# The last routing work of a fused recurrence and expert layer, moved from ahead of the expert loop into its first slots

## The diff under test

- PE's `last()` keeps `turn_1` and `logits` of group 6 only; `turn_1(7)` goes into slot 1 of half 0's loop and `logits(7)` into slot 3. ACT's `last()` runs `norm_h(7)` ahead of `turned_1(6)`; `score(6)`, `turned_1(7)` and `score(7)` come after slots 1, 2 and 3 (`late`), and Silu's table is loaded after slot 0, with no load of Tanh's table.
- Group 7's transposes and logits are written to ps_tab in place of ps_x2T and ps_logit; PE's wait for the last Tanh moves from slot 2 to slot 4, ahead of the y matmuls.
- DVE takes the statistics of group 7's recurrence output right after step 7; `by_tile(7)` (the function that served group 0) adds and takes statistics tile by tile. `rows_cast(5)` goes behind `shift_h(7)`. The choice of group 6 is in slots 1 to 3, its rows in 5; group 7's in 4, 6 and 7. `positions(6)` and `positions(7)` are in PE's slots 5 and 7.
- Behind them everything else moves by up to four slots: half 1's tables to slots 9, 11, 13 and 14, `packed_rows`, `shares`, and `weights`, of which two parts share a slot in half 1's slots 18 to 23 where they did in 21 to 23.
- SP reads the step count and the first eight row numbers before it waits for padding and scatters.

```diff
@@ -61,6 +61,8 @@
+        turned_at = [ps_x2T] * (G - 1) + [ps_tab]
+        logit_at = [ps_logit] * (G - 1) + [ps_tab]
         rows_at = ps_pos[:, 2 * P:2 * P + (GT + 1) * E].rearrange("p (j e) -> p j e", e=E)
@@ -286,8 +288,6 @@
             def blocks(h, most_before):
-                sp.wait_ge(s_pad[h], 48)
-                sp.wait_ge(s_scat[h], 16 * TH[h] * K)
                 most = steps_value(sp, h)
@@ -303,6 +303,8 @@
                 rows = eight(row_of[h], 0, top)
+                sp.wait_ge(s_pad[h], 48)
+                sp.wait_ge(s_scat[h], 16 * TH[h] * K)
                 for u in range(SLOTS):
@@ -454,7 +456,7 @@
                 act.wait_ge(pe_logit, g + 1)
-                act.activation(th_all[:, g * GT:(g + 1) * GT, :].rearrange("p j e -> p (j e)"), ps_logit[:, 0:GT * E],
+                act.activation(th_all[:, g * GT:(g + 1) * GT, :].rearrange("p j e -> p (j e)"), logit_at[g][:, 0:GT * E],
                                ACT.Tanh, scale=0.5).then_inc(a_th, 1)
@@ -502,8 +504,8 @@
                 if routed(g) < GT:
-                    act.copy(xd[:, LEFT[half(g)].start * P:LEFT[half(g)].stop * P], ps_x2T[:, routed(g) * P:])
-                act.copy(xn2T[:], ps_x2T[:]).then_inc(a_x2T, 1)
+                    act.copy(xd[:, LEFT[half(g)].start * P:LEFT[half(g)].stop * P], turned_at[g][:, routed(g) * P:])
+                act.copy(xn2T[:], turned_at[g][:]).then_inc(a_x2T, 1)
@@ -539,13 +541,9 @@
                 std_h(G - 1)
+                norm_h(G - 1)
                 turned_1(G - 2)
-                norm_h(G - 1)
                 std_1(G - 1)
-                act.preload_act_table(ACT.Tanh)
-                score(G - 2)
-                turned_1(G - 1)
-                score(G - 1)
@@ -587,8 +585,19 @@
-            most = [steps_value(act, 0)]
-            act.preload_act_table(ACT.Silu)
+            def late(t):
+                if t == 0:
+                    act.preload_act_table(ACT.Silu)
+                    most.append(steps_value(act, 0))
+                if t == 1:
+                    score(G - 2)
+                if t == 2:
+                    turned_1(G - 1)
+                if t == 3:
+                    score(G - 1)
+            most = []
@@ -614,6 +623,8 @@
                     slot(h, t, t % BODY, stages(t))
+                    if h == 0:
+                        late(t)
                 with act.Fori(FIXED[h] // BODY - 1, most[h] + 2) as q:
@@ -706,6 +717,7 @@
                 dve.wait_ge(a_th, e + 1)
+                ge(dve, v_mask, e)
                 dve.scalar_tensor_tensor(out=biased[:, :, 0:E], in0=th_all[:, e * GT:(e + 1) * GT, :], scalar=0.5,
@@ -796,15 +808,16 @@
-            def first_1():
+            def by_tile(g):
                 for j in range(GT + 1):
+                    t = g * GT + j
                     if j < GT:
-                        dve.wait_ge(a_hn, j + 1)
-                        dve.tensor_tensor(tile(j), tile(j), hn[:, j, :], ALU.add).then_inc(v_x1, 1)
+                        dve.wait_ge(a_hn, t + 1)
+                        dve.tensor_tensor(tile(t), tile(t), hn[:, j, :], ALU.add).then_inc(v_x1, 1)
                     if j:
-                        dve.wait_ge(v_x1, j)
-                        ins = dve.bn_stats(st2[:, j - 1, :], tile(j - 1))
+                        dve.wait_ge(v_x1, t)
+                        ins = dve.bn_stats(st2[:, j - 1, :], tile(t - 1))
                 ins.then_inc(v_st2, 1)
@@ -888,21 +901,13 @@
                 norm_1(G - 2)
-                stats_h(G - 1)
-                spread_h(G - 1)
-                rows_cast(G - 3)
                 inverse_h(G - 1)
                 shift_h(G - 1)
-                add_h(G - 1)
-                stats_1(G - 1)
+                rows_cast(G - 3)
+                by_tile(G - 1)
                 spread_1(G - 1)
                 norm_1(G - 1)
-                best(G - 2)
-                take_out(G - 2)
-                chosen(G - 2)
-                rows(G - 2)
-                rows_cast(G - 2)
@@ -911,7 +916,7 @@
                 inverse_x(3)
-                first_1()
+                by_tile(0)
                 spread_1(0)
@@ -1053,6 +1058,9 @@
                 step(s)
+                if s == G - 1:
+                    stats_h(s)
+                    spread_h(s)
                 if s > GH:
@@ -1123,11 +1131,11 @@
-                if t == 3:
-                    rows(G - 1)
-                if t in (5, 7, 9):
-                    tables(1, (t - 5) // 2)
-                if t == 10:
+                if t in (5, 7):
+                    rows(G - 2 + (t - 5) // 2)
+                if t in (9, 11, 13):
+                    tables(1, (t - 9) // 2)
+                if t == 14:
                     tables(1, 3)
@@ -1135,8 +1143,8 @@
                         packed_rows(1, t + 1)
-                    elif t < 21:
-                        weights(t + 5)
+                    elif t < 18:
+                        weights(t + 2)
                     else:
@@ -1144,24 +1152,31 @@
                         owners_of()
-                elif t == 0:
+                elif t == 1:
+                    best(G - 2)
+                elif t == 2:
+                    take_out(G - 2)
+                elif t == 3:
+                    chosen(G - 2)
+                    packed_rows(0, 0)
+                elif t == 4:
                     best(G - 1)
-                elif t == 1:
+                elif t == 5:
+                    rows_cast(G - 2)
+                elif t == 6:
                     take_out(G - 1)
                     chosen(G - 1)
-                elif t == 2:
-                    packed_rows(0, 0)
-                elif t == 3:
+                elif t == 7:
                     rows_cast(G - 1)
                     scores_of(G - 1)
-                elif t < 10:
-                    packed_rows(0, t - 3)
-                elif t == 11:
+                elif 8 <= t < 14:
+                    packed_rows(0, t - 7)
+                elif t == 14:
                     shares()
-                elif t == 12:
+                elif t == 15:
                     packed_rows(1, 0)
-                elif t > 12:
-                    weights(t - 13)
+                elif t > 15:
+                    weights(t - 16)
@@ -1416,16 +1431,16 @@
                     pe.wait_ge(v_xn2, g * GT + j + 1)
-                    ins = pe.transpose(ps_x2T[:, j * P:(j + 1) * P], xn2_all[:, g * GT + j, :], ident[:])
+                    ins = pe.transpose(turned_at[g][:, j * P:(j + 1) * P], xn2_all[:, g * GT + j, :], ident[:])
                 ins.then_inc(pe_x2T, 1)
                 ge(pe, a_th, g)
-                if g:
+                if 0 < g < G - 1:
                     keep_on_in(ps_logit, 2)
                 for j in range(GT):
-                    ins = pe.matmul(ps_logit[:, j * E:(j + 1) * E], xn2T[:, j * P:(j + 1) * P], gateT[:],
+                    ins = pe.matmul(logit_at[g][:, j * E:(j + 1) * E], xn2T[:, j * P:(j + 1) * P], gateT[:],
                                     start=True, stop=True)
@@ -1449,8 +1464,6 @@
                 logits(G - 2)
-                turn_1(G - 1)
-                logits(G - 1)
@@ -1495,11 +1508,11 @@
-                if t == 3:
-                    positions(G - 1)
-                if t in (5, 7, 9):
-                    tables(1, (t - 5) // 2)
-                if t == 10:
+                if t in (5, 7):
+                    positions(G - 2 + (t - 5) // 2)
+                if t in (9, 11, 13):
+                    tables(1, (t - 9) // 2)
+                if t == 14:
                     tables(1, 3)
@@ -1523,8 +1536,6 @@
                     ins.then_inc(b_xT[h], 1)
-                    if h == 0 and isinstance(t, int) and t == 0:
-                        positions(G - 2)
                 if on[1]:
@@ -1532,12 +1543,13 @@
                     ins.then_inc(b_gu[h], 1)
+                if h == 0 and isinstance(t, int) and t == 1:
+                    turn_1(G - 1)
+                if h == 0 and isinstance(t, int) and t == 3:
+                    logits(G - 1)
                 if on[0]:
                 if on[2]:
-                    if h == 0 and isinstance(t, int) and t == 2:
-                        pe.wait_ge(a_th, G)
                     pe.wait_ge(b_act[h], t - 1)
@@ -1549,6 +1561,9 @@
                         ahead(t)
+                    if h == 0 and isinstance(t, int) and t == 4:
+                        pe.wait_ge(a_th, G)
                     if h and isinstance(t, int) and t in (4, 6):
```

## The program it belongs to

```python
x = x + layernorm(mixer(layernorm(x)))      # mixer: it, rt = sigmoid(x Wi'+bi), sigmoid(x Wr'+br)
                                            #   at = exp(-8 softplus(cap) rt), gx = sqrt(1-at^2) it x
                                            #   h = at h + gx, along the 256 tokens
x = x + layernorm(experts(layernorm(x)))
# experts: scores = sigmoid(x gate'), top 4 of scores + e_bias,
#   weights = the scores of the four over their sum,
#   out = sum over the four of  w * ( (silu(x w1[e]) * (x w3[e])) w2[e] )     96 wide inside
```

## Baseline

| | us |
|---|---|
| median of 3 runs | 349.63 |
| lowest and highest | 348.29 and 388.55 |
| span of the profiled execution | 348.4 |
| busy: PE, DVE, ACT, POOL | 272.0, 252.2, 217.5, 241.5 |

### One profiled run, no edit

The page is one execution under the profiler, slowest core; times in us unless marked ns, Lnnn a source line. Parts: engine busy times, 40 slices in busy tenths (PEclk is TensorE's granted clock), DMA queues, the critical chain, the costliest instruction groups (busy, mean ns, idle before and its releaser), DMA issues.

```text
span 348.4 us, 6419 instructions
## 1 busy us (share of the span) xinstructions
PE 272.0 (78%) x1412; PEld 201.0 (58%) x1413; DVE 252.2 (72%) x937; ACT 217.5 (62%) x538; POOL 241.5 (69%) x280
## 2 busy tenths in 40 slices
PE   4675575878755699999999899999999999988000
PEld 3233253645344599999878798888855555543000
DVE  3889788888896567787444579884466888869963
ACT  6848686888752545566554565555546666868751
POOL 3397777777777777777740377777777777777770
PEclk9986688567665569999999999999999999999655
DMA  4999999941112336677765599978542111224441
GB/s 109 318 303 287 276 271 283 289 131 48 48 51 68 107 119 196 202 213 226 217 191 143 157 237 285 257 198 222 157 119 53 53 53 46 53 54 114 120 116 50
DMA packets 85980, 56.09 MB, mean 161 GB/s; under 512 B 8352, under 2 KB 82368, under 8 KB 85952
## 3 DMA queue, kind: packets, MB, share of 16 engines
q1 hardware_dynamic: 58112, 31.11, 33.2%
q0 software_dynamic: 7168, 14.69, 14.8%
q10 hardware_dynamic: 20672, 9.97, 10.1%
HBM read 25.86 MB, written 29.88 MB: 160 GB/s over the span
## 4 chain that ended last, share of the span: by engine, by line
PE 56%; DVE 16%; ACT 9%; POOL 7%; issue 6%; DMA 3%; SPq 1%; ACTq 1%; POOLq 0%; DVEq 0%
PE bank L1531 13%; PE bank L1559 9%; POOL yk L402 7%; PE bank L1543 5%; PE bank L1524 4%; PE bank L1599 4%; PE bank L1591 4%; PE bank L1596 4%; PE bank L1395 3%; PE bank L1428 2%; PE bank L1412 2%; ACT hn L439 2%; DMA xb<-xs_dram 1%; DVE hT L845 1%; DVE left L721 1%
## 5 line engine op out<-in xcount | busy, mean ns | idle before, releaser
L402 POOL DMA_INDIRECT yk<-ys_dram,row_ys x112 | 109.0, 973 | 50.7 <-issue 30.2
L393 POOL DMA_INDIRECT xs_dram<-xn_all,row_xs x112 | 112.6, 1005 | 36.0 <-issue 33.9
L1531 PE MATMUL bank<-w,xbT 128*128 x304 | 64.7, 337 | 2.1 <-ACT xbT L599 2.1
L1067 DVE TENSOR_TENSOR act_a<-silu,bank 128x192 f32<-128x192 f32 x76 | 26.8, 353 | 34.7 <-ACT silu L602 33.8
L1531 PEld LDWEIGHTS bank<-w,xbT 128*128 128x128 f32 x304 | 49.1, 196 | 3.0 <-issue 2.7
L1559 PE MATMUL bank<-w2s,aT 96*128 x304 | 48.2, 281 | 0.1
L599 ACT COPY xbT<-bank 128x256 f32<-128x256 f32 x76 | 28.1, 372 | 30.2 <-PE bank L1524 27.8
L1559 PEld LDWEIGHTS bank<-w2s,aT 96*128 96x128 f32 x304 | 39.9, 191 | 2.2 <-issue 1.6
L602 ACT ACTIVATE silu<-bank 128x192 f32<-128x192 f32 x76 | 25.1, 330 | 23.9 <-PE bank L1531 23.2
L1076 DVE COPY yb<-bank 128x256 f32<-128x256 f32 x76 | 32.0, 422 | 7.0 <-PE bank L1559 5.9
L632 ACT ACTIVATE yk<-yk,wt_all 128x128 f32<-128x128 f32 x100 | 31.5, 389 | 3.7 <-DMA yk<-ys_dram,row_ys 3.7
(11 more groups left out here) (210 smaller groups left out, 495.1 us busy)
## 6 DMA issues: line engine op xcount, KB each, us to landing
xb<-xs_dram SPq DMA_DIRECT2D x152, 64.0 KB
ys_dram<-yb ACTq DMA_DIRECT2D x76, 128.0 KB
ys_dram<-zeros SPq DMA_DIRECT2D x2, 2560.0 KB, 15.2
xs_dram<-zeros SPq DMA_DIRECT2D x2, 2048.0 KB, 15.0
x_sb<-in_L_attn_x_dram SPq DMA_DIRECT2D x8, 256.0 KB, 5.4
xs_dram<-xn_all,row_xs POOLq DMA_INDIRECT x112
yk<-ys_dram,row_ys POOLq DMA_INDIRECT x112, 2.5
w2s<-in_L_ffn_w_dram SPq DMA_DIRECT2D x1, 1536.0 KB, 17.1
```

Of the source, the lines that this page charges most:

```text
L393: pool.indirect_dma_start(out=xs[h], out_offset=bass.IndirectOffsetOnAxis(ap=row_xs[:, j, k:k + 1], axis=0), in_=xn2_all[:, j, :], in_offs ...
L402: pool.indirect_dma_start(out=yk[h][:, j - h * TP, k, :], out_offset=None, in_=ys[h], in_offset=bass.IndirectOffsetOnAxis(ap=row_ys[:, j, ...
L1531: ins = pe.matmul(ps_gu[o][:, b * 2 * I:(b + 1) * 2 * I].rearrange("t (w a i) -> t w a i", w=2, a=1), xbT[:, o, b, :], w13[:, :, bass.ds(e ...
```

## Timing with the edit

Change in run time: -1.2%.

| | before | after |
|---|---|---|
| median, us | 350.92 of 4 runs | 344.76 of 4 runs |
| lowest and highest | 348.29 and 388.55 | 344.18 and 345.44 |
| span of the profiled execution | 348.4 | 343.4 |

The ratio is 0.9876, with a 95% interval of 0.9828 to 0.9925; the run of 388.55 is a disturbed one and is in no ratio. A second set, 12 runs against 16 of before, gave 345.53 against 349.16, a ratio of 0.9899 [0.9867, 0.9931]. At 349.6 us of before the first ratio is 4.3 us and the second 3.5. So the change makes the kernel faster by 2.4 to 4.6 us in the better measured set, by about 1%; the forecast had counted anything under 2% as no clear change.

A forecast was written before the change was run, and what follows sets the result against it. POOL's gathers bound the end, released by half 0's expert loop through the first gather. 7.4 won before slot 5 less 1.4 gives 6.0 us, 4.7 to 6.6 by the clock; 5.7 taken, so 343.9 us, range 341.9 to 347.2.

The forecast's parts named there:

- The mixer's tail: Before the loop: logits(6) starts at 110.75 instead of 110.05 and hands over at 112.7 for 111.96, 0.7 us lost.
- Slots 0 to 4 and the clock: Half 0's first slots: slot 5 starts at 122.05 for 129.44, 7.4 us won, with the clock rising at 117.
- Slots 5 to 15: Half 0's later slots: moved-in positions, the wait for mask(7) and shares lose 0.35 + 0.25 + 0.6 + 0.2 = 1.4 us.
- Half 1: Half 1's loop: paired weights cost at most 4 us, under 8.6 us of slack before its gathers, so nothing.
- The first gather: POOL's first gather, behind half 0's last stores, comes near 189.8 instead of 195.50, gathers still 1.25 us apart.
- the sum's base: Profiled span 348.4 less 5.7 is 342.7; the median run stands 1.2 us above the span, so 343.9.
- the step on SP: SP's first load: 1.8 us after the scatter wait shrink to about 0.2; without the edit PE waits a few tenths.
- The Tanh reloads: ACT: Silu's table lacks Tanh, so each score brings two loads, 5.1 us; gain 0.6, time 349.0; chance 0.03.
- DVE bounds the early slots: Slots 3 to 8 each wait some 0.5 us for act_a or yb; 2.7 us go, time 346.6; chance 0.17.
- Better than summed: Clock up at 114 and no loss at masks: 7.2 us won, 342.4 or less; chance 0.12.
- Nothing moves: First gather held by something other than the last store, or a gate binds: 349.6; chance 0.05.
- slower: Clock stays low behind small ACT gaps, 1.5 us more per slot; eight or nine such slots exceed 356.7; chance 0.03.

The follow-up runs named there:

- slots_alone: Changed kernel with group 7's statistics put back where they stood before, leaving the moves into the slots and SP's order: 345.81 us, ratio 0.9876 to before.
- before_no_gaps: Kernel before with unread transposes in PE's gaps up to slot 1, so the clock rises early: 348.54 us, ratio 0.9976 to before.
- mask_early: Changed kernel with DVE's take_out(7) moved from slot 6 to 5 and rows_cast(6) from slot 5 to behind chosen(7) in 6: 346.97 us in one run.
- h1_hold3: Changed kernel with 27 unread transposes on PE, 3 us, in slot 20 of half 1's loop: 346.90 us in a single run.
- h1_hold11: Changed kernel with 100 unread transposes on PE, 11 us, in slot 20 of half 1's loop: 351.22 us in a single run.
- after_again: The changed kernel itself, profiled a second time with nothing changed: 345.53 us.
- sp_order_undone: Changed kernel with SP's waits for padding and scatters back ahead of reading the step count and first eight row numbers: 346.85 us in one run.
- h0_hold3: Changed kernel with 27 unread transposes on PE, 3 us, in slot 20 of half 0's loop: 346.78 us in a single run.
- tanh_reloads: Changed kernel with Tanh's table loaded ahead of score(6) and score(7) and Silu's after each: 347.98 us, ratio 0.9954 to before.
- fill_ahead: Changed kernel with 7 and 6 unread transposes around turn_1(6) in PE's last(): 342.67 us in one run.
- both: Changed kernel with the edits of mask_early and fill_ahead together: 343.67 us, ratio 0.9837 to before.

## Looking back

### Why the prediction was right, and where it was not

**The mixer's tail.** `logits(6)` was put at 110.75 and its hand-over at 112.7; they came at 110.39 and 112.12. Right, 0.6 us on the careful side, 0.2 of it because PE hands over 1.73 us after it starts, not 1.95.

**Slots 0 to 4 and the clock.** Slot 5 at 122.05, it was 121.85; in that two small errors offset each other, the early slot 0 and slots 0 to 4, which took 9.73 us for 9.35. The clock at 117, it was 116.7. The step that puts the table load under `turn_1(7)` held (load 113.21 to 114.49, PE without a gap until 118.3), and so did the gap ahead of `logits(7)`, 0.44 us for 0.6. That the slots carry the gain, and not the clock alone, is shown by slots_alone against before_no_gaps. Neither the point 117 nor the early end of 114 had a row of its own behind it: across the runs of after's form it was 116.7 to 119.7, all inside the range that the prediction gave (114 to 120.5), and slots 0 to 4 took 9.73 us at 116.7, 11.16 at 119.0 and 11.19 at 119.7. I took a value near the early side of what the chip does.

**Slots 5 to 15.** 1.4 us were put down as lost. From slot 5 to slot 15 it was 17.42 us before and 18.74 after, 1.3 more. The wait for mask(7) is there, 0.50 us for 0.6, and mask_early took it away.

**Half 1.** The doubled weights cost something in the loop: slots 18 to 24 took 11.28 us for 9.71, so 1.6, where at most 4 had been allowed. The gathers and the tail don't move, and h1_hold3 shows that 3 us more don't either. The 8.6 us of slack were read from the gathers alone; h1_hold11 shows the dense tiles as a second place where it ends. With 11 us of hold there was an end of 4.2 us to pay in the trace, 1.3 in the gathers and 2.9 in the tail, of which the gathers show only 1.3. The conclusion held, the account of it was incomplete, and the margin was some 4 to 5 us (estimates above), not 8.6. Had the weights cost the 4 us that were allowed, "nothing" would have been a close thing.

**The first gather.** 189.8, it was 189.72. There is luck in a hit that close. Half 1's slot 0 came at 185.11, 6.5 us earlier than before, more than the 6.0 of the sum; but the first gather stood 4.61 us behind it, where the prediction had kept the 3.86 of before, and in the other profiles that lag is 3.71 to 5.24. The rest of the sum held except for the gathers themselves, which were taken as equal and took 143.24 us for 142.51 from first to last; over the profiles here in which no gather was held up it was 142.06 to 144.00. So the profiled span fell by 5.0 us for 5.7.

**The size in time.** 5.7 us were predicted, and the better set measured 3.5 (2.4 to 4.6). Two steps are behind it. The first is the sum's base. Time less span of one execution is 1.7 to 1.9 us in these runs, not 1.2: by that the profiled execution of before took some 350.2 (348.4 + 1.8), where the medians of before were 349.2 to 349.7 in the other sets, and the sum took its gaps for those of every run. The second is the step on SP, that without the edit "PE would wait a few tenths" and with it pair 0 is in when PE asks: it took the scatters' landing and the mixer's end as fixed against each other. They are not. In after_again the mixer is early and the scatters are late, PE waits 2.17 us for xb, the clock comes 2.3 us later, and slot 5 is 21.68 us behind turn in place of 18.54, 3.1 us of the trace's gain.

The kernel before has 15 us between turn and slot 0, and its one profile has no wait for xb there (slot 0 at 118.59, its loads from 110.55 on), so a fast mixer should help it in full. No second profile of it was taken, but its runs point that way. An early turn goes with a high mean clock over the execution: 0.891 to 0.901 in after_again, sp_order_undone and h1_hold11, 0.873 to 0.879 in after, h0_hold3, h1_hold3 and mask_early. Of the 16 runs of before in the second set the three fastest (346.64 to 346.85) had a mean clock of 0.881 to 0.886 and the five slowest (350.42 to 350.88) 0.855 to 0.872, a correlation of -0.83 of time and clock; among the 12 runs of the change beside them there is none (-0.17). That is a correlation, not an experiment, but it says what the profiles say: the executions in which the mixer is fast are worth some 3 us to before and next to nothing to the changed kernel. How often the executions of after are of the one kind or the other can't be read from two profiles; of the five other profiles of the same code up to slot 5 or nearly so, h1_hold11 and sp_order_undone, both with an early turn, look like after_again (slot 5 21.34 and 21.98 us behind turn), h0_hold3, h1_hold3 and mask_early, all with a later turn, like the first (18.66, 18.87 and 18.64).

**The rivals.** *The Tanh reloads*: the rows show one load. tanh_reloads shows what the rival would have left: a ratio of 0.9954, for 0.9899. Its sum gave 349.0 and it measured 347.98, since ACT hid more of the loads than the sum had it. The Trainium skill (ScalarE: Activation LUTs, "Table sets: the hidden batching unit") names no set for silu and puts a load at about 2.7 us. The same page, under "What ACT_TABLE_LOAD costs", splits that into 1283 ns for the load and a drain of about 1380 ns. The load agrees with these traces, 1.28 us each; the drain does not show in them: in after the next copy starts 0.02 us behind the load (114.51), and ACT had been busy until the load began. So the prediction's "twice this trace's" set a whole switch against a load alone. The rows show Tanh served by Silu's table. *DVE bounds the early slots*: no row has PE waiting for act_a in slots 3 to 8. *Better than summed*: the change alone did not do that. fill_ahead had the early clock of it (110.4) and a span 7.5 us under before's, with two fillers, in one run of 342.67. *Nothing moves* and *slower*: the 11.03 us ahead of the first gather, and its 5.78 us earlier start, exclude the first; the clock rose by 119.7 in every profiled execution of after's form. The fear behind *slower* is seen in both, where the clock did fall again behind small gaps, for some 3.4 us (114.1 to 117.5).

### What to carry to other kernels

Find the one chain that releases the last serial stage and move what stands ahead of it under a loop; the gain goes as far as the next thing that sets the loop's start (here the scatters' landing and a load), whose margin has to be read over several executions, not in one. Measure an edit between an anchor ahead of it and one behind it, let repeated runs tell its worth, and don't add the gains of two edits that close the same gap (6.7 and 2.7 gave 7.4). Slack read at one consumer is only a bound: hold the engine for known lengths and see where it comes out.

### What the runs showed of the hardware

- The same code reached the same point (turn) between 101.49 and 104.66 us, and POOL's first scatter started between 32.80 and 34.27; the two don't move together.
- 112 gathers of one size took 142.06 to 144.00 us from first to last, in kernels that don't differ in them; single ones are longer than the usual 0.94 us (1.99, 1.51 and 1.10 in after).
- With PE busy without a break the clock rose at 110.4 in fill_ahead, and in both it rose at 110.7 and was lost at 114.1, behind the stretch of 112 to 114, in which PE was busy for 1.32 us; slots 0 to 4 took 8.31 us with the rise at 110.4, 9.73 at 116.7, 11.19 at 119.7.
- From the last scatter's start to SP's first load it was 2.45 to 2.50 us in nine profiles with the registers read ahead of the wait (after, after_again and kernels like them; 3.10 in fill_ahead, whose last scatter was early), and 4.08 to 4.10 in the four with the reads behind it: the reads of a step count and eight row numbers cost SP 1.6 us.
- Tanh runs with Silu's table loaded, in 0.27 and 0.28 us for a group, with no load of its own.
